# A two-layer attention and expert kernel: who stores a head's results, and where routing steps and row scatters stand

## The edit

The stores of a head's transposed rows and of its shared expert's answers are issued by SyncE (`head_transfers`) rather than by ScalarE. In the second retention, the routing of batch 3, the first half's table and the slots are set to other chunks. GpSimd scatters the second layer's rows of batches 2 and 3 after layer 0's second set of gathers, where it was batch 3 alone. Layer 0's first routing table and its slots are made from attention tile 3 of batch 3 on, one tile earlier, with one batch's slots in each of the tiles 4 to 7.

```diff
-TRANSFERS = [..., ("S", 1, (0, 1, 2)),
-             ("G", 0, (4, 5, 6, 7)), ("S", 1, (3,)), ("S", 1, (4, 5, 6, 7)), ...]
+TRANSFERS = [..., ("S", 1, (0, 1)),
+             ("G", 0, (4, 5, 6, 7)), ("S", 1, (2, 3)), ("S", 1, (4, 5, 6, 7)), ...]
-RANKS_R = {0: {4: 0, 7: 1}, 1: {0: 2, 1: 3}, ...}
-ROW_R = {0: (1, 0, 1), 1: (2, 1, 0), 3: (7, 1, 1)}
+RANKS_R = {0: {4: 0, 7: 1}, 1: {0: 2, 2: 3}, ...}
+ROW_R = {0: (1, 0, 1), 1: (4, 1, 0), 3: (7, 1, 1)}
-           1: {(0, 3): ("mask", 1, 3), (1, 0): ("table", 1, 0)},
+           1: {(1, 2): ("mask", 1, 3), (3, 0): ("table", 1, 0)},
-          ("R", 1): [("E", 3), *(("S", 1, j) for j in range(PER)), ("N", 0, 0), ("N", 0, 1)],
+          ("R", 1): [*free(3), ("E", 3), ("N", 0, 0), ("S", 1, 0), ("S", 1, 1), ("N", 0, 1), ("S", 1, 2), ("S", 1, 3)],
-          ("R", 4): [("N", 3, 0), ("N", 3, 1), *free(8), ("N", 4, 0)],
+          ("R", 4): [("N", 3, 0), *free(4), ("N", 3, 1), *free(4), ("N", 4, 0)],
...
+            def head_transfers(first):
+                def transposed_out(b):
+                    sp.wait_ge(xT1_a, b + 1)
+                    sp.wait_ge(xT1_d, b + 1)
+                    sp.dma_start(d_xT[b], xT1[b % 2]).then_inc(xT_out[b % 2], 16)
+
+                def answers_out(b, h):
+                    sp.wait_ge(z_y, 2 * b + h + 1)
+                    sp.dma_start(d_z[b][:, h * BANK:(h + 1) * BANK], xeT[:, h, :]).then_inc(z_out[h], 16)
+
+                transposed_out(first)
+                transposed_out(first + 1)
+                for b in {0: (0, 1), 2: (2,), 6: (3,)}.get(first, ()):
+                    transposed_in(b)
+                for b in (first, first + 1):
+                    for h in range(2):
+                        answers_out(b, h)
...
                 elif kind == "L":
-                    if k == 0:
-                        transposed_in(0)
-                        transposed_in(1)
-                    if k == 2:
-                        transposed_in(2)
-                    back_transfers(kind, k)
-                    if k == 6:
-                        transposed_in(3)
+                    parts = back_transfers(kind, k)
+                    step(parts)
+                    head_transfers(k)
+                    rest(parts)
...
             def head(first, at):
-                def transposed_out(b):
-                    act.wait_ge(xT1_a, b + 1)
-                    act.wait_ge(xT1_d, b + 1)
-                    act.dma_start(d_xT[b], xT1[b % 2]).then_inc(xT_out[b % 2], 16)
-
...
                     nc.scalar.copy(xeT[:, u % 2, :], bank[7 - h]).then_inc(z_y, 1)
-                    act.wait_ge(z_y, u + 1)
-                    act.dma_start(d_z[b][:, h * BANK:(h + 1) * BANK], xeT[:, u % 2, :]).then_inc(z_out[h], 16)
...
                 gated(first, 0)
                 step(work)
-                transposed_out(first)
                 gated(first, 1)
                 step(work)
                 answered(first, 0)
-                transposed_out(second)
                 gated(second, 0)
...
                     if b == 3:
-                        if q == 4:
+                        if q == 3:
                             router_table(0, 0)
-                        if q in (5, 6):
-                            rest(router_slots(0, q - 5))
+                        if q >= PER:
+                            rest(router_slots(0, q - PER))
                         if q == 7:
-                            rest(router_slots(0, 2))
-                            rest(router_slots(0, 3))
                             router_row(0, 0)
```

More of the change, by code:

```diff
@@ L48 @@
          ("M", (0, 1)), ("R", (2,)), ("L", 4), ("L", 6), ("R", (3,)), ("M", (1, 0)), ("R", (4,)), ("M", (1, 1)), ("R", (5, 6, 7))]
-TRANSFERS = [("S", 0, (0, 1, 2, 3)), ("G", 0, (0, 1, 2, 3)), ("S", 0, (4, 5, 6, 7)), ("S", 1, (0, 1, 2)),
-             ("G", 0, (4, 5, 6, 7)), ("S", 1, (3,)), ("S", 1, (4, 5, 6, 7)), ("G", 1, (0, 1, 2, 3, 4, 5, 6, 7))]
-RANKS_R = {0: {4: 0, 7: 1}, 1: {0: 2, 1: 3}, 3: {0: 4, 2: 5, 4: 6, 6: 7}}
-ROW_R = {0: (1, 0, 1), 1: (2, 1, 0), 3: (7, 1, 1)}
+TRANSFERS = [("S", 0, (0, 1, 2, 3)), ("G", 0, (0, 1, 2, 3)), ("S", 0, (4, 5, 6, 7)), ("S", 1, (0, 1)),
+             ("G", 0, (4, 5, 6, 7)), ("S", 1, (2, 3)), ("S", 1, (4, 5, 6, 7)), ("G", 1, (0, 1, 2, 3, 4, 5, 6, 7))]
+RANKS_R = {0: {4: 0, 7: 1}, 1: {0: 2, 2: 3}, 3: {0: 4, 2: 5, 4: 6, 6: 7}}
+ROW_R = {0: (1, 0, 1), 1: (4, 1, 0), 3: (7, 1, 1)}
 STEPS_R = {0: {(0, 0): ("table", 0, 1), (3, 3): ("mask", 1, 0), (5, 3): ("mask", 1, 1)},
-           1: {(0, 3): ("mask", 1, 3), (1, 0): ("table", 1, 0)},
+           1: {(1, 2): ("mask", 1, 3), (3, 0): ("table", 1, 0)},
            3: {(6, 1): ("table", 1, 1)}}
@@ L484, in back_transfers @@
                         sp.dma_start(flat(ts), d_s[b]).then_inc(ts_in, 16)
+                        yield
                         sp.wait_ge(x1_ready, 2 * (b + 1))
@@ L557, in _ @@
                             sp.dma_start(d_ret[c], flat(ret[c % 2])).then_inc(ret_out[c % 2], 16)
-                        back_transfers(kind, b)
+                        rest(back_transfers(kind, b))
             sp.wait_ge(y_ready, 2 * B)
```

## The computation

```python
xn = _layernorm(x)
s = _L0_attn_ref(xn, W_Q, W_K, W_V)           # softmax(Q K^T / sqrt(128)) V, one head
g = _silu(_L0_ffn_ref(xn, ...))               # 8 experts, 2 per token, 128 hidden
x = x + s * g
xn = _layernorm(x)
s = _L1_attn_ref(xn, ...)                     # retention: 8 heads, rope, silu, causal decay,
                                              # summed over heads, then a group norm
g = _silu(_L1_ffn_ref(xn, ...))               # 32 experts, 4 per token, 64 hidden, with a capacity,
                                              # plus one shared expert for every token
x = x + s * g
```

## Where the time went without the edit

| what | value |
|---|---|
| median of 3 runs | 1768.04 us (1764.02 to 1769.06) |
| profiled execution, own time | 1760.6 us |
| its span | 1758.8 us |
| TensorE matmul busy | 1615.8 us, 92% |
| VectorE busy | 1113.8 us, 63% |
| ScalarE busy | 964.1 us, 55% |
| GpSimd busy | 1014.8 us, 58% |
| chain that ended last, share on TensorE | 67% |

### One profiled run, no edit

The page is one execution under the profiler, slowest core; times in us unless marked ns, Lnnn a source line. Parts: engine busy times, 40 slices in busy tenths (PEclk is TensorE's granted clock), DMA queues, the critical chain, the costliest instruction groups (busy, mean ns, idle before and its releaser), DMA issues.

```text
span 1758.8 us, 33455 instructions
## 1 busy us (share of the span) xinstructions
PE 1615.8 (92%) x11440; PEld 1424.1 (81%) x11440; DVE 1113.8 (63%) x2774; ACT 964.1 (55%) x1689; POOL 1014.8 (58%) x926
## 2 busy tenths in 40 slices
PE   5999998999799889999989997888988889999997
PEld 4777776967599678888977987887978879989897
DVE  4555763546487688665865787656655555676766
ACT  3555553347477455535754754546644446666665
POOL 0000573058567418875876007777888888888880
PEclk9999998999899999999998998999999999999999
DMA  3533435646513301478464005891349973444350
GB/s 117 203 126 127 145 108 178 180 118 190 172 56 104 121 9 56 121 196 185 100 194 155 1 1 154 239 268 52 85 96 238 252 185 78 64 84 85 53 101 17
DMA packets 239842, 220.48 MB, mean 125 GB/s; under 512 B 20928, under 2 KB 207680, under 8 KB 239680
## 3 DMA queue, kind: packets, MB, share of 16 engines
q1 hardware_dynamic: 111264, 108.45, 20.5%
q0 software_dynamic: 58112, 63.75, 17.3%
q10 hardware_dynamic: 70304, 46.15, 8.3%
HBM read 102.38 MB, written 115.88 MB: 124 GB/s over the span
## 4 chain that ended last, share of the span: by engine, by line
PE 67%; DVE 14%; DMA 8%; issue 4%; ACT 4%; POOL 2%; ACTq 0%; SPq 0%; DVEq 0%; POOLq 0%
PE psum L1848 6%; PE psum L1770 5%; PE psum L1838 5%; PE psum L1666 5%; PE psum L1677 5%; DMA xe<-rows_in 5%; PE psum L1874 4%; PE psum L1827 4%; PE psum L1859 4%; PE psum L1867 4%; PE psum L1829 4%; PE psum L1828 4%; PE psum L1794 3%; PE psum L1728 3%; PE psum L1759 2%
## 5 line engine op out<-in xcount | busy, mean ns | idle before, releaser
L645 POOL DMA_INDIRECT yk<-rows_out,slots x384 | 546.1, 1422 | 218.4 <-issue 113.2
L610 POOL DMA_INDIRECT rows_in<-sc,slots x384 | 397.1, 1034 | 117.3 <-issue 88.7
L992 ACT ACTIVATE qT<-psum 128x512 f32<-128x512 f32 x256 | 139.2, 595 | 139.7 <-PE psum L1838 139.5
L605 POOL COPY sc<-wk 128x4 f32<-128x4 f32 x96 | 27.1, 283 | 288.8 <-DVE wk L1203 153.0
L1482 DVE TENSOR_TENSOR v<-psum,causal 128x512 f32<-128x512 f32 x128 | 87.8, 690 | 166.3 <-PE psum L1848 166.0
L884 ACT COPY xT<-psum 128x512 f32<-128x512 f32 x256 | 144.7, 593 | 82.6 <-PE psum L1829 76.0
L1827 PE MATMUL psum<-w_hi,x_hi 128*128 128x512 f32 x384 | 171.0, 445 | 18.8 <-DVE x_lo L1458 17.1
L1770 PE MATMUL psum<-gu,xeT 128*128 x928 | 158.5, 316 | 0.0
L843 ACT COPY xeT<-psum 128x512 f32<-128x512 f32 x116 | 67.9, 585 | 163.0 <-PE psum L1759 162.7
L1838 PE MATMUL psum<-ident,xT 128*128 128x128 f32 x1024 | 135.4, 275 | 21.0 <-ACT qT L992 20.9
L1829 PE MATMUL psum<-w_hi,x_lo 128*128 128x512 f32 x384 | 153.8, 401 | 0.0
(11 more groups left out here) (192 smaller groups left out, 3365.9 us busy)
## 6 DMA issues: line engine op xcount, KB each, us to landing
xe<-rows_in SPq DMA_DIRECT2D x116, 264.0 KB, 3.7
rows_out<-ye ACTq DMA_DIRECT2D x116, 256.0 KB, 3.8
rows_in<-gu SPq DMA_DIRECT2D x44, 480.0 KB
sc<-d_xn POOLq DMA_DIRECT2D x32, 256.0 KB, 3.8
d_xn<-xn SPq DMA_DIRECT2D x13, 512.0 KB, 3.4
rows_in<-sc,slots POOLq DMA_INDIRECT x384
yk<-rows_out,slots POOLq DMA_INDIRECT x384, 3.5
rows_in<-gu SPq DMA_DIRECT2D x11, 432.0 KB, 6.4
```

The lines of the kernel that those rows point to most:

```text
L610: nc.gpsimd.indirect_dma_start(rows_in[layer][part_h], bass.IndirectOffsetOnAxis(ap=slots[layer][b][:, j:j + 1], axis=0), sc[at][:, t, :], ...
L645: nc.gpsimd.indirect_dma_start(back_place(layer, b)[:, t, :], None, rows_out[layer][part_of(b)], bass.IndirectOffsetOnAxis(ap=slots[layer] ...
```

## Expected

TensorE was taken to set the pace, with only its idle gaps recoverable. Terms 5.2 + 6.2 + 1 + 5 + 1.9 = 19 us off 1768 gave 1749 us, range 1738 to 1761.

## Timing with the edit

The edit saved 1.6% of the run time.

The changed kernel takes 1734.3 us (median of 6 runs, 1728.51 to 1743.38), against 1765.17 us of before in the same comparison (6 runs): a ratio of 0.9838, 95% interval 0.9817 to 0.9860.

The account below looks back on a forecast made before the run.

Parts of the forecast that it names:

- only TensorE's idle gaps can come back: Whole kernel: TensorE is busy for most of the span and sets the pace, so only its idle time can be gained.
- The first table one tile sooner: First mixture: table and slots move up one attention tile, cutting TensorE's 6.74 us wait for gathered rows; 5.2 us counted.
- the scatter ends as much sooner as it starts: Ahead of the first mixture's row load: GpSimd's scatter runs without a pause, so an earlier start fully carries to its end.
- The head's wait of 6.2 us: Head before the first retention: SyncE brings transposed rows back before TensorE needs them, removing its 6.16 us idle; all 6.2 counted.
- the other heads: Heads after the first: they lose only a few issues on ScalarE; 1 us counted.
- Spreading the routing steps: Second retention: crowded first chunks delay VectorE, and TensorE waits 6.5 us for ScalarE's silu; spread work should fit, 5 us.
- The second mixture's 1.91 us: Start of the second mixture: the store waiting for batch 0's normalization goes chunks earlier, which takes the whole 1.91 us wait.
- The danger named, GpSimd's later scatter: Second layer's first mixture: batches 2 and 3 scattered behind four batches of gathers may make it wait; time near 1778 us.

## Afterwards

### Why the forecast had the right side and too small a gain

The gain, 1765 to 1734 us, came mainly from two places: the first head, which fell from 32.2 to 22.1 us, for the most part because SyncE has the transposed rows back from HBM before TensorE needs them (6.8 us, by putting that store back), and the second retention, which fell from 114.6 to 105.0 us because VectorE's routing steps are spread over its chunks. A third place, the fifth retention (105.5 to 102.4 us), wasn't in the forecast. The forecast was 1749 us, and its lower bound, 1738, was above the measured median.

**The step that made the gain too small: that only TensorE's idle gaps can come back.** The forecast took waits at their length or less and held TensorE's busy time fixed. But the busy time fell by 9.8 us, from 1615.8 to 1606.0, for the same 11,440 matmuls. Of this 3.6 us lie in the first head, 3.9 in the second retention and 1.5 in the fifth, and in each the granted clock rose to 1.00, from 0.84, 0.96 and 0.98. The fifth retention's 3.1 us had no term at all. Two terms that brought little, 5.2 and 1.9 us, made up for a part of this; that the sum came as near as it did is luck.

**The first table one tile sooner was priced at 5.2 us and brought 1.3 at most.** The step that failed here: that the scatter ends as much sooner as it starts, and that the row load goes out when it ends. The scatter did begin 6 us sooner (185.6 in place of 191.7 us), but its last piece was issued only 3.7 us sooner (277.77 in place of 281.48). And SyncE issues the load behind its store of batch 5's attention, and that store can't go before attention's last tile. The load went out at 285.82 in place of 287.98. With the three first loads moved ahead of that store and of the zero stores, they went out at 279.57 and the mixture began 4.2 us sooner. A wait that has two gates shows only the later one: in the kernel before, the load was held by the scatter up to 287.9 us, and the store in front of it had gone out at 286.

**The head's wait of 6.2 us was rightly read, and mis-sized: the head gave 10.1 us.** Three parts make up most of it: the wait itself, 1.7 us behind it (9.8 us in place of 8.1 from the first projection to the retention), and 1.6 us ahead of it. In the kernel before, the wait and the stretch behind it ran so (length, busy time of TensorE, its weight loads, VectorE, ScalarE and GpSimd with their counts, then the granted clock, the DMA share and GB/s):

```profile
468.00:473.00 5.00, 0.61 (x2) 0.52 (x3) 0.75 (x3) 0.99 (x3) 3.74 (x4) 0.62 1.03 303
473.00:482.00 9.00, 8.50 (x40) 7.00 (x38) 5.33 (x8) 5.46 (x9) 0.00 (x0) 0.83 0.72 233
```

TensorE stood still up to 472.39 and came back at a lower clock: after the first, five projections took 0.43 us each, where later ones took 0.23, near the ratio of the levels 1.2 GHz and 2.4 GHz. The Trainium skill, "TensorE: Matmul & The Clock Gate", Part 1, says that the engine falls to half rate when it has been idle; this trace agrees.

The part ahead of the wait, a stretch of the kernel before in the same columns, and eight matmuls in TensorE's timeline, before and after:

```profile
455.00:460.00 5.00, 5.00 (x14) 2.59 (x14) 0.43 (x2) 0.60 (x1) 4.09 (x4) 0.66 0.21 40
```

```profile
455.68 5.30 PE L1905 MATMUL psum<-hT,gus 128*128 128x512 f32 x8
```

```profile
454.08 3.68 PE L1910 MATMUL psum<-hT,gus 128*128 128x512 f32 x8
```

Here TensorE was busy throughout, and the clock was 0.66 all the same. ScalarE had not yet issued any of the stores that the change moves (the first went out at 460.22), so this part can't be put down to when they went out. The same dip came back in one run only, the one with the answers' stores back on ScalarE; why is open.

Putting only the rows' store back on ScalarE cost 6.8 us of the head: TensorE waited 4.1 us again and came back slow. Putting only the answers' stores back cost 3.6: 1.7 for the dip, and about 1.9 in which TensorE waited for ScalarE, itself held by a store that took 7.23 us to land. SyncE, no longer busy with the answers, had started the next batch's loads among these stores. The kernel before had no such wait, so these 1.9 us are a loss avoided and not a part of the gain. What the answers' move may have given over the kernel before is a shorter way of the rows: their load took 6.77 us there, beside two of the answers' stores, and 4.49 with the answers on SyncE and the rows on ScalarE. That is argued from the times; no run shows it alone.

The same move was worth nothing that can be told from spread in the other heads, for which 1 us was counted: with the rows back on ScalarE the second head took 23.9 us, less than the changed kernel's 27.3, and it took 23.9 in three runs with the rows on SyncE too.

**Spreading the routing steps was priced at 5 us and gave 9.6, of which 1.6 went back in the next mixture, at a lower clock.** The cause was right: with the old steps put back the stage took 113.4 us again, and TensorE's wait for ScalarE's silu went from 1.4 to 6.3 us; with GpSimd's order alone put back the stage stayed at 105.1. GpSimd also had less to do beside this stage (36.4 us in place of 63.3), which no run parts from the steps, but no engine's wait in it was put down to GpSimd. The term was mis-sized: it counted 5 us of one wait's 6.5 and nothing else. The waits fell by 6.4 us in all, the one on VectorE's retained tile among them, and TensorE's busy time fell by 3.9 us (103.5 to 99.6) as the granted clock went from 0.96 to 1.00.

**The second mixture's 1.91 us were counted as a gain and weren't one.** SyncE's loads did go out earlier, at 685 us in place of 722. But TensorE then stood still for 2.56 us with nothing outstanding, most likely in its own reading of the experts, which had been hidden behind the rows' wait. With the old routing steps put back, the loads again were out in time, and it stood for 1.91 us, just as long as before.

**The line for the fifth retention had no term.** It moves one group norm four steps later. Put back alone, it made that stage 4.6 us longer, in one run. It was overlooked as a detail of the plan, though it did the same thing as the change in the second retention: it took VectorE work out of a crowded chunk.

**The danger named, GpSimd's later scatter, didn't come, and the order was needed.** The second layer's first mixture took 127.6 us as before (127.7). With the old order and the new steps the third retention took 106.9 us in place of 98.1 and the kernel 1749.38 us. The forecast read this part only as a risk; it was the condition of another part's gain.

Of the sum, then, 19 us of forecast were 5.2 + 6.2 + 1 + 5 + 1.9, and the traces have 1.3, 10.1, nothing sure, 8.0 (9.6 less 1.6), nothing, and 3.1 that was missing. The other stages together differ by about 4 us, in stages that vary as much between kernels where nothing was changed.

### What to carry to other kernels

Before a wait is counted as gained, look for the next gate behind it: the issuing queue's own program order, and what the waiting engine still has to do itself. Where TensorE's wait goes, count the matmuls behind it at the higher clock too. And where work is handed out in steps beside a bound engine, read each chunk's length: uneven chunks (in the second retention the longest took 19 us before and 14 after) show what spreading is worth, and whoever consumes the moved results has to move with them.

### What the runs showed of the hardware

Changing the issuer of a DMA paid by when it was issued. In the first head the DMA share was 0.19 from 456 to 460 us and 1.05 from 460 to 463 in the kernel before; in the changed one it was 0.90 from 452 to 456 and 1.03 from 456 to 460. The engines that carry the data were as full, only sooner. The Trainium skill, "DMA: Bandwidth & Descriptors", in "Issuing engines are not separate DMA queues" and its rules, says that spreading issues over engines brings no bandwidth and saves only the issuer's time; this agrees, with the addition that the issuer's waits counted for more than its 0.3 to 1.1 us of issuing.

At the start of a mixture, where TensorE reads its experts into registers, it stood still although its rows lay ready: in the second mixture for 2.56 to 2.59 us in six kernels and for 1.91 in the one with the old routing steps, and for 2.61 in the first mixture when its loads went out early. That it is the reading is argued from the program's order; no run took it away.

The clock also fell while TensorE was recorded busy for all of 5 us: to 0.66 from 455 to 460 us in the kernel before, and to 0.79 in the same stretch with the answers on ScalarE. In the six other kernels the head ran at 1.00 there, and the clock was at 0.74 in attention's last tiles instead. So a stage's time can move by 1.6 us or so with the place where such a dip falls. Why it falls where it does is open.
